# Where the query weight and the key weight of the cross attention are split in layer 1 of a decoder kernel

### What is the reference?

```python
# layer 1: linear attention, then a feed-forward block
q = phi((h @ wq)); k = phi((h @ wk)); v = h @ wv      # 16 heads of 64, causal sums
x = x + attn @ wo
x = x + (gelu(h2 @ w1 + b1) @ w2 + b2)
# layer 2: cross attention on a context of 375 rows
q = (xn @ Wq); kv = cn @ Wkv                          # Wq 256 x 1024, Wkv 256 x 2048
attn = softmax(where(mask, (q * scale) @ k.T, neg))
# layer 3: a mixture of 8 experts, 2 for each token
```

### What does the change do?

The four chunks of the key weight are split in steps 12, 14, 16 and 18 instead of 11 to 14. The four chunks of the query weight leave the attention steps: ScalarE writes their high parts after the eight Gelu tiles, ahead of its copies of the last pieces, and VectorE writes their low parts after the eight feed-forward tiles, ahead of the low parts of pieces 8 and 9. The work itself is the same.

```diff
-        SPLIT_STEPS = {"v": range(4, 8), "k": range(11, 15), "q": range(18, 22)}
+        SPLIT_STEPS = {"v": (4, 5, 6, 7), "k": (12, 14, 16, 18)}
...
@@ ScalarE, body(g), after the Gelu tiles
                 else:
+                    for c in range(CHUNKS):
+                        head_split_high("q", c)
                     head_high(HEAD_PIECES[8:])
...
@@ VectorE, body(g), after the feed-forward tiles
                 if is_last(g):
+                    for c in range(CHUNKS):
+                        head_split_low("q", c)
                     head_low(HEAD_PIECES[8:10])
                 dve.wait_ge(xs_done, g + 1)
```

### What does the profiler show before the change?

One profiled execution on the slowest core, in us unless ns is written; L12 is line 12 of the kernel. 1 busy time (PEld: TensorE's weight loads), 2 busy tenths in 40 slices (PEclk: granted clock), 3 DMA queues, 4 the chain that ended last, 5 costly groups with the idle time before them and its releaser, 6 DMA issues. The chain is left out here.

```text
span 357.2 us, 8300 instructions; the slowest of 8 cores (346.1 to 357.2 us)
## 1 busy us (share of the span) xinstructions
PE 306.5 (86%) x3130; PEld 228.1 (64%) x3130; DVE 249.8 (70%) x640; ACT 214.9 (60%) x465; POOL 111.9 (31%) x196
## 2 busy tenths in 40 slices
PE   0949898998969999869869899999989979876992
PEld 0924356897966488535546676667656858666991
DVE  0744660847557955877668897888788895689954
ACT  1466885645146621458468786788577883587730
POOL 0150002542166401103265546554243641140002
PEclk9988999999689999999969999999999995999998
DMA  6963123120300000410610303021030823299101
GB/s 165 297 177 120 32 86 119 28 92 3 117 2 0 3 0 2 138 71 2 183 61 0 119 3 120 1 78 44 0 120 0 281 76 119 46 309 323 37 4 51
DMA packets 19935, 30.62 MB, mean 86 GB/s; under 512 B 1748, under 2 KB 16068, under 8 KB 19896
## 3 DMA queue, kind: packets, MB, share of 16 engines
q1 hardware_dynamic: 19896, 30.10, 26.7%
HBM read 29.64 MB, written 0.46 MB: 84 GB/s over the span
## 5 line engine op out<-in xcount | busy, mean ns | idle before, releaser
L2281 POOL TENSOR_SCALAR arena<-arena,p_rec 112x375 f32<-112x375 f32 x64 | 45.7, 715 | 81.0 <-DVE p_rec L2084 81.0
L2060 DVE CUSTOM_DVE_ANT_0 arena<-b_s,arena 112x375 f32<-112x375 f32 x64 | 34.5, 542 | 13.0 <-PE b_s L1670 9.9
L1680 PE MATMUL pair<-ident,arena 112*125 112x112 f32 x192 | 36.1, 301 | 6.9 <-POOL arena L2281 6.1
L1680 PEld LDWEIGHTS pair<-ident,arena 112*125 112x125 f32 x192 | 28.7, 199 | 18.3 <-issue 8.3
L1902 ACT ACTIVATE arena<-arena,neg_max 112x375 f32<-112x375 f32 x64 | 39.0, 609 | 0.4 <-DVE neg_max L2060 0.4
L1909 ACT ACTIVATE arena<-pair 125x336 f16<-125x336 f32 x64 | 28.7, 449 | 17.5 <-PE pair L1680 17.3
L79 PE MATMUL b_pb<-arena 128*128 128x375 f16 (+2 forms) x100 | 35.4, 354 | 1.9 <-DVE arena L2029 1.2
L81 PE MATMUL b_pb<-arena 128*128 128x375 f16 (+2 forms) x100 | 35.2, 352 | 0.0
L80 PE MATMUL b_pb<-arena 128*128 128x375 f16 (+2 forms) x100 | 35.1, 351 | 0.0
L2089 DVE TENSOR_TENSOR arena<-pair,arena 125x336 f16<-125x336 f32 x64 | 31.8, 498 | 2.4 <-ACT arena L1909 2.0
L1201 POOL TENSOR_SCALAR_AFFINE_SELECT sm<-sm 112x448 f32<-112x448 f32 x16 | 9.7, 621 | 47.9 <-ACT sm L884 47.6
(11 more groups left out here) (363 smaller groups left out, 986.3 us busy)
## 6 DMA issues: line engine op xcount, KB each, us to landing
w_raw<-in_L_ffn_W_dram SPq DMA_DIRECT2D x10, 1024.0 KB, 6.0
arena<-in_L_ffn_W_dram SPq DMA_DIRECT2D x6, 1024.0 KB, 7.6
head_stage<-in_L_xattn_Wkv_dram SPq DMA_DIRECT2D x2, 1024.0 KB, 9.7
ff<-in_L_attn_w_dram SPq DMA_DIRECT2D x2, 1024.0 KB, 5.8
arena<-in_ctx_dram SPq DMA_DIRECT2D x4, 375.0 KB
a_turned<-in_wq_turned_dram SPq DMA_DIRECT2D x2, 512.0 KB, 7.4
a_turned<-in_wk_turned_dram SPq DMA_DIRECT2D x2, 512.0 KB, 10.0
ff<-in_L_attn_wv_dram SPq DMA_DIRECT2D x1, 1024.0 KB, 10.9
```

What stands on the lines that cost most here:

```text
L1680: mm = pe.transpose(t_ps[h % 2][0:JP, t * T:(t + 1) * T], p32[:, h % 4, t * JP:(t + 1) * JP], ident[0:T, 0:T])
L2060: dve.tensor_tensor_reduce(s_neg[:, h % 4, :], s_ps[h % 2][0:T, 0:S2], mask_bias[:, par, :], -1.0, 3.4e38, ALU.add, ALU.min, neg_max[:, h ...
L2281: pool.tensor_scalar(p32[:, h % 4, :], p32[:, h % 4, :], p_rec[:, h % 4:h % 4 + 1], 0.0, ALU.mult, ALU.add).then_inc(p_norm_done, 1)
```

### What were the times without the change?

| what | value |
|---|---|
| time, two runs | 357.68 and 368.7 us, median 363.19 us |
| profiled execution, its own time | 358.98 us |
| its span on the slowest core (core 7) | 357.2 us; the eight cores 346.1 to 357.2 us |
| TensorE (PE) busy | 306.5 us, 86% |
| VectorE (DVE) busy | 249.8 us, 70% |
| ScalarE (ACT) busy | 214.9 us, 60% |
| GpSimd (POOL) busy | 111.9 us, 31% |
| mean granted TensorE clock, core 7 | 0.948 of full speed; the other cores 0.959 to 0.977 |
| one chunk split, high part on ACT / low part on DVE | 0.63 us / 0.68 us, 12 of each |

### What was predicted before the run?

The prediction took TensorE to be bound by VectorE in the last attention steps. Savings of 0.6 + 1.0 us, with 0 added, took 358.98 us to 357.4 us, rounded down to 357 us for the clock; range 353.5 to 361.5 us.

### Faster or slower?

The edit saved 0.92% of the run time.

| | before | after |
|---|---|---|
| median of all executions | 369.01 us (14) | 365.22 us (15) |
| lowest execution | 357.58 us | 353.56 us |
| profiled execution, its own time | 358.98 us | 353.56 us |
| span of the slowest core in it | 357.2 us | 351.8 us |

The ratio after to before is 0.9908, with a 95% interval of 0.9869 to 0.9947: about 0.9% faster, 1.9 to 4.7 us of 358 us.

What follows compares the result with a forecast made beforehand.

Steps and rivals of the forecast that it cites:

- VectorE's split of a key chunk in step 13: Last attention steps, layer 1: the chunk at 85.85 us delays a division TensorE waits for; moving it saves some 0.6 us.
- The query chunk ahead of the low part of the last turned output: End of attention: without it, and with ScalarE's copy 0.5 us earlier, VectorE starts the low part 1.0 us sooner.
- The query split behind the feed-forward tiles: End of layer 1: four added chunks take about 2.5 us on VectorE, but add 0 to the time.
- the first output row: After the feed-forward tiles: its sum comes up to 1 us late, a delay gone before the last row.
- this sum: Saving over the last attention steps and query split: 0.6 + 1.0 us, with 0 added, 1.6 us less.
- a little for the clock: Rounding 357.4 down to 357 us, for some TensorE low-clock time that may go with shorter waits.
- The rival of the prediction: Half-clock stretches shift onto output projection matmuls, costing 2 to 4 us on the slowest core; no separate chance given.

### Why was the prediction right and wrong?

VectorE's split of a key chunk in step 13 was said to cost about 0.6 us ahead of a division that TensorE waits for, and this was right: from step 10 to the second output row of the attention every one of 16 cores took 0.60 us less, and with the key part of the change alone all eight cores did too.

The query chunk ahead of the low part of the last turned output was said to cost 1.0 us, half of it through ScalarE's copy of the high part. Right again: TensorE's wait there fell from 2.87 to 1.90 us, 0.97 us, on every core, with the query part alone as well as with both; with the key part alone it stayed at 2.78 us on six cores, and was 3.27 and 4.21 us on two on which ScalarE had to wait for the load of the query weight.

The query split behind the feed-forward tiles was said to add nothing to the end, and it added nothing: from the fourth attention row to layer 2 it took 39.37 us before and after. A detail was off: the first output row was said to come up to 1 us late; it was summed 4.96 us after the start of the last Gelu tile instead of 4.88 us, 0.08 us later. The four low parts took 2.41 us from start to start without a wait, because ScalarE had begun their high parts beside the last tiles, and two idle times of VectorE that had stood there, 0.25 and 1.90 us, were gone.

The main cause of the measured outcome is thus these two waits for VectorE in the last attention steps, 0.60 + 0.97 = 1.57 us, found on all 16 cores traced with the change and each alone with its own part of the edit.

What failed is the step from this sum to a time. The prediction subtracted 1.6 us, and a little for the clock, from one profiled execution of 358.98 us and gave 357 us, with a range up to 361.5 us. The six executions that the ratio compares took 353.56 to 357.38 us, within the range, but 9 of all 15 took 365 us or more, and their median was 365.22 us, outside it; before the change, 8 of 14 took 368 us or more. The two times on record before, 357.68 and 368.7 us, already lay 11 us apart, and the prediction placed itself wholly at the lower one, without a term for the other.

The size of the gain was short as well: the ratio says 1.9 to 4.7 us, the mean span of the cores 2.35 us (standard error 0.34 us), against 1.57 us from the waits. The term that was too small is the clock's, 0.4 us. The mean granted clock rose from 0.965 to 0.968 over the cores of the same executions, and among the cores of one kernel a span is 3.3 to 4.4 us shorter for each 0.01 more of clock; by this estimate, 1.0 to 1.4 us go with the clock, enough to cover the rest of 0.8 us. With the key part alone and with the query part alone the mean span also fell by more than the segment, 1.36 us against 0.60 us and 1.67 us against 0.97 us. But in layer 1 the 32 traced cores show no net gain from the clock: the stretch between rows 2 and 3 was on average 0.24 us longer after, and the last one 1.26 us shorter, of which 0.97 us is the wait; together 1.63 us of gain with the 0.60 us, against 1.57 us from the waits alone. From layer 2 to the end the same cores took 207.4 us after and 207.7 us before, a difference that their scatter hides. So where the rest of about 0.8 us arises, and why the clock was higher, stays open; part of it can be scatter.

The rival of the prediction, a fall of the clock moved onto the projection and an end at 361 us, didn't come: 5 of 16 cores had such a fall after the change, at 1.66 us each, and 8 of 16 before, at 1.55 to 1.67 us. The Trainium skill (TensorE: Matmul & The Clock Gate, What's actually happening) says that the window in which the clock gate judges the array is free-running and doesn't start with the kernel. The traces fit it, without proving it: two cores of one execution, with the same 1.90 us of idle time, parted into 5.72 and 7.39 us for the same stretch.

### What carries over to other kernels?

An engine here takes its work in the order of the program. Work that nobody needs soon is therefore cheap only where nothing that is waited for stands behind it. Look for the row whose releaser is a busy engine, and see which rows stand ahead of it in that engine's order. What can leave that place is worth the time from its start to the start of the next row, here 0.60 us, plus what another engine's part of it delays. Put it where the engine idles and its next reader is far off, and check there that the segment has kept its length (39.37 us both times). When work is moved, look also at the load that its buffer waits for: with the last key chunk three steps later and the query chunks only one, two cores waited 0.57 and 1.08 us for the query weight.

Compare kernels segment by segment and core by core before comparing totals: here segments at equal clock agreed to 0.02 us where the span of the slowest core scattered by several microseconds. And before a gain is subtracted from a time, look at how far the times of one kernel lie apart (here 357.68 and 368.7 us).

### What did the runs show of the hardware that was not expected?

TensorE's granted clock fell to half around the last output projection of the attention on some cores of an execution and not on others. The fall cost 1.66 us after the change (7.39 against 5.73 us for the stretch) and 1.55 to 1.67 us before: 13 to 17 of the projection's 24 matmuls followed one another at 0.21 us instead of 0.11 us.

Whether a core paid it went with the time between the second and the third output row just before. After the change the five cores with 10.87 us or more fell, the five with 10.70 to 10.86 us and the six with 9.22 to 9.25 us didn't; before, the eight with 9.22 to 9.68 us fell and the eight with 10.45 us or more didn't. The fall also came at another point: before the change TensorE had resumed after its idle time and run at full clock for 0.8 to 1.2 us, after the change the projection was at half clock from its first matmul on.

The idle time ahead of the projection counts too, but not alone. With 2.57 us of filler matmuls in most of it none of eight cores fell. With 1.90 us 5 of 24 fell (none of the eight with the query part alone), with 2.87 us 8 of 16. With the key part alone, none of the six cores that stood idle for 2.78 us fell, and both that stood idle for 3.27 and 4.21 us did.
